# Moving the input loads and the stores behind the first group's stack on SyncE, and splitting the stack's wait

## Chip, cores and metric

The kernel runs on one core of one Trainium2 chip. The metric is the device time of one execution in microseconds (us), here the median of three.

## What is computed

One cross-attention layer with a feed-forward part, for 8 batches of 512 rows of width 256, 16 heads of width 16:

```python
q = (query @ Wq + bq)      # query: x;  key and values: ctx_1024
k = (key @ Wk + bk)
v = (values @ Wv + bv)
scores = einsum('bhqd,bhkd->bhqk', q, k) / sqrt(16)
scores = where(j < i, scores, -1e30)          # strictly earlier keys; row 0 gives 0
ctx = einsum('bhqk,bhkd->bhqd', softmax(scores), v)
x = layer_norm(query + ctx @ Wo + bo) ; out = layer_norm(x + relu(x @ W1 + b1) @ W2 + b2)
```

## The kernel before

Each float32 product is made from parts. Weights and activations of the linear layers are split in a high and a low float32r part and multiplied three times (line 906). For the scores, Q and K are split in three bf16 parts each, high, middle and low, in the tile qk_part: ScalarE writes the high part (line 680, semaphore qk_hi), VectorE the rest (line 830), ScalarE the middle part (line 705, qk_mid), GpSimd the low part (line 556, qk_lo). Each of the four pieces of a batch (K0, K1, Q0, Q1) adds one to each of the three semaphores, and Q1 is the last.

The **stack** puts six pairs of these parts under each other, 16 rows for each pair, so that one matmul over 96 rows gives a head's scores. The pairs are listed in Q_PARTS and K_PARTS: pair 0 is high with high, pairs 1 to 3 need high and middle parts, pairs 4 and 5 need a low part. The 16 heads make four groups of four. For a group g there are 12 DMAs from qk_part to qk_stack (line 454), six for the heads with e = 0 and six for those with e = 1, of 64 KB each. All stand in one queue, SyncE's (SP in the trace). Two semaphores for each group, stack_loaded[g][0] and [1], count them.

The batches run in repetitions rep from -1 to 9, and each repetition has four rounds r, one for a group. A round has ten slots. In a slot TensorE computes scores for the maxima of a later group (units n0 to n9, line 928; n0 waits for stack_loaded with e = 0 and n2 for that with e = 1) and transposed scores for the softmax (scores_T, line 947). VectorE adds the mask and takes the maxima (line 762). At the end of a group's maxima, the step mT transposes them on TensorE (line 983), and ScalarE and VectorE (lines 671 and 822) make the tile shift; SyncE loads it under the stack with two DMAs (line 461), and the round that uses the group's scores_T waits for it. Other steps (V, oT, AT, aW, yT, h, z) fill the slots in an order written out by hand in the tables FIRST, MAIN, NEXT and LAST.

SyncE's order in a repetition is the function iteration in block.sync. In round r = 0, 2 and 3 it first loads the stack of a group and then the shift. In round r = 1 it does the shift first, then load_inputs (x_in and c_in of a later batch, 512 KB each, lines 441 and 442), then the two stores of a finished batch (line 509, each behind a wait for z_ready), and then the stack of group 0 of the next batch. That stack waits for the middle part of Q1. SyncE does all this in program order, so whatever waits there holds what is behind it. Repetition -1 has only the projections and the maxima of groups 0 and 1 of batch 0, after SyncE has issued all weight, bias and row loads.

Of the kernel before, what the change touches and what calls it, by code (L numbers as in the profile page):

```python
# [19 lines left out]
BATCHES, S, D, H, DK, FF = 8, 512, 256, 16, 16, 1024  # L20
# [7 lines left out]
SLOTS = 10  # L28
# [8 lines left out]
Q_PARTS = (0, 0, 1, 1, 0, 2)  # L37
K_PARTS = (0, 1, 0, 1, 2, 0)
# [200 lines left out]
def round_of(rep, name):  # L239

    return next(r for r, n in scratch_order(rep) if n == name)


def batch_of(r, step):

    kind = step.split()[-1] if step.split()[0] in ("mid", "last") else step
    if kind in ("hi c", "lo c", "hi x", "lo x"):
        return 2 if r >= 2 else 1
    if kind[0] in "KQ":
        return 1  # L250
    if kind in UNITS:
        return 0 if r < 2 else 1
    if kind[0] == "V" or kind.startswith("keep") or kind == "pv0":
        return 0
    if kind == "mT":
        return 1 if r == GROUPS - 1 else 0
    if kind in ("oT", "o", "pv13", "pv2"):
        return -1 if r == 0 else 0
    if kind[0] == "z" or "2" in kind or kind.startswith("out"):
        return -1 if r >= 2 else -2  # L260
    return -1


def live(rep, off):
    return 0 <= rep + off < BATCHES
# [15 lines left out]
def bass_xattn(nc, x_T_in, c_T_in, x, Wq, bq, Wk, bk, Wv, bv, Wo, bo, ln1_g, ln1_b, W1, b1, W2, b2, ln2_g, ln2_b, out):  # L281
# [8 lines left out]
    with ExitStack() as stack:  # L290
        def sb(name, shape, dt):
            return stack.enter_context(nc.sbuf_tensor(name, shape, dt))
# [4 lines left out]
        def sem(name):  # L297
            return stack.enter_context(nc.semaphore(name))
# [6 lines left out]
        qk_stack = sb("qk_stack", [P, 2, GROUPS, GH, S], bf16)  # L305
# [10 lines left out]
        qk_part = sb("qk_part", [P, 6, KD, S], bf16)  # L316
# [54 lines left out]
        stack_loaded = [[sem(f"stack_loaded{g}_{e}") for e in range(2)] for g in range(GROUPS)]  # L371
# [5 lines left out]
        st_full, exp_done = sem("st_full"), sem("exp_done")  # L377
# [6 lines left out]
        qk_hi, qk_mid, qk_lo = sem("qk_hi"), sem("qk_mid"), sem("qk_lo")  # L384
# [15 lines left out]
        pool_passed, dve_passed, sp_passed = sem("pool_passed"), sem("dve_passed"), sem("sp_passed")  # L400

        def after(eng, semaphore, count):

            if count > 0:
                eng.wait_ge(semaphore, count)
# [10 lines left out]
        def wait_released(eng, it, rep, r, name):  # L416
            bank, count = use(it, rep, r, name)
            eng.wait_ge(scr_free[bank], count + 1)

        def iterations(eng, iteration):  # L420
            for rep in range(-1, BATCHES + 2):
                iteration(rep, rep)

        def y_of(rep, off):
            return y_last if rep + off == BATCHES - 1 else y
# [4 lines left out]
        def steps_of(engine, rep, r, s):  # L430

            return [step for step in plan(rep)[engine][r].get(s, []) if live(rep, batch_of(r, step))
                    and not (step[:2] in ("hi", "lo") and rep + batch_of(r, step) == 0)]

        block = stack.enter_context(nc.Block())


        @block.sync
        def _(sp):
            def load_inputs(b):  # L440
                sp.dma_start(x_in[:], x_cols[b]).then_inc(x_loaded, 16)
                sp.dma_start(c_in[:], c_cols[b]).then_inc(c_loaded, 16)

            def load_stack(b, g):


                for e in range(2):
                    rows = slice(DK * (2 * g + e), DK * (2 * g + e + 1))
                    for i, (pq, pk) in enumerate(zip(Q_PARTS, K_PARTS)):
                        if e == 0 and i == 0:  # L450
                            sp.wait_ge(qk_mid, 4 * (b + 1))
                        if e == 0 and i == 4:
                            sp.wait_ge(qk_lo, 4 * (b + 1))
                        sp.dma_start(qk_stack[DK * i:DK * (i + 1), :, g, 2 * e:2 * e + 2, :].rearrange(  # L454
                                         "p a h n -> p a (h n)"),
                                     qk_part[rows, pq:pk + 4:pk + 3 - pq, :, :].rearrange("p a c n -> p a (c n)"))\
                          .then_inc(stack_loaded[g][e], 16)

            def load_shift(g, parity):
                for part in range(2):  # L460
                    sp.dma_start(q_stack[STACK + part:STACK + part + 1, g, :, :].rearrange(
                                     "o h (t n) -> o (h t) n", t=QT), shift[:, parity, part, :])\
                      .then_inc(shift_loaded[g], 16)

            def load_weight(i, dram):
                sp.dma_start(WEIGHTS[i][0], dram.rearrange("(k p) n -> p k n", p=P)).then_inc(weight_loaded[i], 16)

            sp.dma_start(c_in[:], c_cols[0]).then_inc(c_loaded, 16)
            load_weight(0, Wk)
            sp.dma_start(x_in[:], x_cols[0]).then_inc(x_loaded, 16)  # L470
            load_weight(1, Wq)
            with nc.allow_non_contiguous_dma(reason="a few hundred biases and gains, one per partition"):
                for col, vec in ((bk_col, bk), (bq_col, bq)):
                    sp.dma_start(col[:], vec.rearrange("(k p) -> p k", p=P)).then_inc(bias_loaded, 16)
                for i, dram in ((2, Wv), (3, Wo), (4, W1), (5, W2)):
                    load_weight(i, dram)
                for col, vec in ((g1_col, ln1_g), (b1n_col, ln1_b), (b1_col, b1)):
                    sp.dma_start(col[:], vec.rearrange("(k p) -> p k", p=P)).then_inc(const_loaded, 16)
            for row, vec in ((bv_row[:], bv), (bo_row[:], bo), (g1_row[:], ln1_g), (b1n_row, ln1_b), (b2_row[:], b2),
                             (g2_row[:], ln2_g), (b2n_row[:], ln2_b)):  # L480
                sp.dma_start(row, vec.rearrange("(o n) -> o n", o=1).broadcast_to([P, D])).then_inc(const_loaded, 16)

            def iteration(it, rep):
                for r in range(GROUPS):
                    n = 4 * it + r

                    off, g = (0, 3) if r == 0 else (1, r - 1)
                    if live(rep, off) and r != 1:
                        after(sp, st_full, SLOTS * n)
                        sp.sem_inc(sp_passed)  # L490
                        load_stack(it + off, g)
                    if live(rep, batch_of(r, "mT")):
                        wait_released(sp, it, rep, r, "mT")
                        load_shift((r + 1) % GROUPS, (r + 1) % 2)
                    if r == 0 and live(rep, -1):
                        if rep == BATCHES:
                            sp.wait_ge(x_lo, LO_PIECES * BATCHES)
                        elif live(rep, -2):
                            wait_released(sp, it, rep, round_of(rep, "z3"), "z3")
                        sp.dma_start(y_of(rep, -1)[:], x_rows[it - 1]).then_inc(res_loaded, 16)  # L500
                    if r == 1 and live(rep, 2):
                        if live(rep, 1):
                            sp.wait_ge(x_lo, LO_PIECES * (it + 2))
                            sp.wait_ge(c_lo, LO_PIECES * (it + 2))
                        load_inputs(it + 2)
                    if r == 1 and live(rep, -2):
                        for u in range(2):
                            sp.wait_ge(z_ready, QT * (it - 2) + 2 * u + 2)
                            sp.dma_start(out_rows[it - 2][:, 2 * u:2 * u + 2, :], z[:, 2 * u:2 * u + 2, :])\
                              .then_inc(stored, 16)  # L510
                    if live(rep, off) and r == 1:
                        after(sp, st_full, SLOTS * n)
                        sp.sem_inc(sp_passed)
                        load_stack(it + off, g)

            iterations(sp, iteration)
            sp.wait_ge(stored, 32 * BATCHES)

# [558 lines left out]
```

## Time and profile before

| | us |
|---|---|
| median of 3 runs | 627.86 (626.98 to 628.28) |
| the profiled execution | 627.98 |
| its span | 626.3 |
| TensorE busy | 568.8 (91%) |
| VectorE busy | 457.5 (73%) |
| ScalarE busy | 363.2 (58%) |
| GpSimd busy | 324.3 (52%) |

The span is what the trace covers; the execution's own time is 1.7 us longer. Busy shares are means over the whole span: they don't say which stretch is bound by which engine. SyncE's DMA issues aren't counted as busy; in the timeline they stand as SPq. Their length is the time until the queue took the transfer, not the transfer itself. A bracket at the end of a timeline row is the engine's idle time before it and what ended it.

### The profile page before, as it was taken

The numbers are of one execution on the slowest core, as the hardware profiler recorded it, in microseconds if no ns is written. First come the engines' busy times: TensorE is split into PE (matmuls) and PEld (weight loads), VectorE is DVE, ScalarE is ACT, GpSimd is POOL, SyncE is SP. The second block draws the span as 40 slices with busy tenths as digits, with TensorE's granted clock in tenths as the row PEclk, the third lists the DMA queues.
The fourth block names the chain that finished last, engine by engine and source line by source line (L and its number), as shares of the span: only waits on it lengthen the run. The fifth ranks groups of instructions, "written<-read, shape, count | busy, mean of one in ns | idle before, by whom it ended". The sixth has DMA issues, their size and how long they took to land.

```text
span 626.3 us, 12291 instructions
## 1 busy us (share of the span) xinstructions
PE 568.8 (91%) x4076; PEld 384.1 (61%) x4076; DVE 457.5 (73%) x1607; ACT 363.2 (58%) x647; POOL 324.3 (52%) x441
## 2 busy tenths in 40 slices
PE   6178979999999999999998999999999999899795
PEld 3115435656875677747775677647765676566675
DVE  2286877887789777987789777986789758833845
ACT  4403756778366863778366753778366844684260
POOL 6642514744386634953485535851494525434753
PEclk8657989999999999999999999999999999989999
DMA  8764454353216323353216413443315312100001
GB/s 263 164 104 67 108 92 73 108 97 52 38 50 158 60 40 73 123 94 51 49 40 165 68 30 80 125 80 51 53 52 102 62 30 64 43 27 1 18 17 35
DMA packets 39007, 47.10 MB, mean 75 GB/s; under 512 B 11168, under 2 KB 22304, under 8 KB 38944
## 3 DMA queue, kind: packets, MB, share of 16 engines
q1 hardware_dynamic: 38944, 46.31, 35.1%
q8 instruction: 33, 0.54, 0.3%
q14 instruction: 30, 0.25, 0.1%
HBM read 16.65 MB, written 4.19 MB: 33 GB/s over the span
## 4 chain that ended last, share of the span: by engine, by line
PE 61%; DVE 14%; SPq 11%; issue 5%; DMA 3%; ACT 3%; POOL 1%; ACTq 0%; POOLq 0%; DVEq 0%
PE scratch L906 37%; SPq L454 10%; PE o_ps L964 8%; PE scores_T L947 7%; PE scores L928 7%; DVE scores L762 4%; PE scratch L971 2%; DVE stat L780 2%; ACT x_T_hi L699 1%; DVE maxima L762 1%; DMA qk_stack<-shift 1%; DMA probs<-in_L_xattn_Wq_dram 1%; DVE y L794 1%; DMA qk_stack<-qk_part 1%; DVE hid_lo L858 1%
## 5 line engine op out<-in xcount | busy, mean ns | idle before, releaser
L762 DVE CUSTOM_DVE_ANT_0 scores<-scores,mask 128x384 f32<-128x384 f32 (+3 forms) x512 | 239.5, 513 | 66.8 <-PE scores L928 65.4
L660 ACT ACTIVATE probs<-scores_T 128x512 f32<-128x512 f32 x320 | 181.1, 597 | 118.8 <-PE scores_T L947 115.0
L542 POOL TENSOR_SCALAR_AFFINE_SELECT probs<-probs 128x512 f32<-128x512 f32 x128 | 80.8, 643 | 188.0 <-ACT probs L660 188.0
L928 PE MATMUL scores<-qk_stack 96*128 96x384 bf16 (+3 forms) x512 | 124.2, 315 | 22.4 <-DMA qk_stack<-qk_part 16.7
L947 PE MATMUL scores_T<-qk_stack 98*128 98x384 bf16 (+3 forms) x512 | 119.2, 306 | 6.5 <-DMA qk_stack<-shift 5.0
L928 PEld LDWEIGHTS scores<-qk_stack 96*128 96x128 bf16 x512 | 39.9, 99 | 82.2 <-DVE maxima L762 32.0
L964 PE MATMUL o_ps<-probs,v_aug 128*32 128x512 f32 (+3 forms) x1024 | 85.7, 443 | 0.0
L906 PE MATMUL scratch<-w_hi,hid_hi 128*128 128x256 f32 x256 | 75.3, 294 | 1.4 <-ACT hid_hi L699 1.4
L947 PEld LDWEIGHTS scores_T<-qk_stack 98*128 98x128 bf16 x512 | 41.6, 99 | 52.7 <-issue 21.3
L906 PE MATMUL scratch<-w_lo,hid_hi 128*128 128x256 f32 x256 | 72.4, 283 | 0.0
L906 PE MATMUL scratch<-w_hi,hid_lo 128*128 128x256 f32 x256 | 72.2, 282 | 0.0
L762 DVE DVE_READ_ACCUMULATOR2_ANT maxima<- 128x1 f32 x512 | 71.9, 140 | 0.0
L816 DVE TENSOR_TENSOR hid_lo<-whole,hid_hi 128x512 fp32r<-128x512 f32 x64 | 49.1, 775 | 25.9 <-ACT hid_hi L699 25.7
L561 POOL TENSOR_TENSOR rstd<-ve,minus_half 128x1 f32<-128x1 f32 (+1 forms) x49 | 29.9, 610 | 70.2 <-DVE ve L789 70.2
L906 PE MATMUL scratch<-x_T_hi,w_hi 128*128 128x512 f32 x128 | 58.9, 460 | 5.7 <-DVE x_T_lo L816 5.5
L698 ACT ACTIVATE whole<-scratch,b_col 128x512 f32<-128x512 f32 x64 | 44.1, 689 | 21.1 <-PE scratch L906 17.3
L906 PE MATMUL scratch<-x_T_lo,w_hi 128*128 128x512 f32 x128 | 51.3, 401 | 0.0
L906 PE MATMUL scratch<-x_T_hi,w_lo 128*128 128x512 f32 x128 | 51.3, 401 | 0.0
L906 PEld LDWEIGHTS scratch<-w_hi,hid_hi 128*128 128x128 f32 x256 | 48.9, 191 | 3.4 <-ACT hid_hi L699 1.8
L906 PEld LDWEIGHTS scratch<-w_lo,hid_hi 128*128 128x128 f32 x256 | 48.9, 191 | 0.2
L906 PEld LDWEIGHTS scratch<-w_hi,hid_lo 128*128 128x128 f32 x256 | 48.9, 191 | 0.0
L964 PEld LDWEIGHTS o_ps<-probs,v_aug 128*32 128x32 f32 x1024 | 24.8, 109 | 32.5 <-issue 29.7
(120 smaller groups left out, 1054.6 us busy)
## 6 DMA issues: line engine op xcount, KB each, us to landing
qk_stack<-qk_part SPq DMA_DIRECT2D x384, 64.0 KB, 2.4
c_in<-in_ctx_T_dram SPq DMA_DIRECT2D x8, 512.0 KB, 5.1
x_in<-in_x_T_dram SPq DMA_DIRECT2D x8, 512.0 KB, 4.0
out_dram<-z SPq DMA_DIRECT2D x16, 256.0 KB, 3.7
y<-in_x_dram SPq DMA_DIRECT2D x7, 512.0 KB, 3.4
probs<-in_L_xattn_W_dram SPq DMA_DIRECT2D x1, 1024.0 KB, 9.9
v_aug<-in_L_xattn_W_dram SPq DMA_DIRECT2D x1, 1024.0 KB, 12.3
qk_stack<-shift SPq DMA_DIRECT2D x64, 4.0 KB, 1.7
```

Of the source, the lines that this page charges most:

```text
L454: sp.dma_start(qk_stack[DK * i:DK * (i + 1), :, g, 2 * e:2 * e + 2, :].rearrange("p a h n -> p a (h n)"), qk_part[rows, pq:pk + 4:pk + 3 - ...
L542: nc.gpsimd.affine_select(out=part, in_=part, compare_op=ALU.is_gt, fill=0.0, base=0, pattern=[[0, GH], [1, P]], channel_multiplier=-1).th ...
L561: nc.gpsimd.tensor_tensor(rstd[:, lo:hi], ve[:, lo:hi], minus_half[:, 0:hi - lo], ALU.pow).then_inc(done, 1)
L660: nc.scalar.activation(dst, bank, ACT.Exp, scale=SCALE).then_inc(exp_done, 1)
L698: nc.scalar.activation(whole[:, j % 2, :], src, **how)
L762: last = nc.vector.tensor_tensor_reduce(bank[:, at:at + w], bank[:, at:at + w], earlier, 1.0, LOWEST, ALU.add, ALU.max, top[:, h, qt:qt + 1])
L780: last = nc.vector.bn_stats(stat[:, t, :], rows[:, t, :])
L816: nc.vector.tensor_tensor(lo[:, k, :], whole[:, j % 2, :], hi[:, k, :].bitcast(fp32), ALU.subtract).then_inc(whole_lo, 1)
L906: last = nc.tensor.matmul(dst, lhs[a][k], rhs[b][k], start=(k == 0 and i == 0), stop=(k == chunks - 1 and i == 2))
L928: last = nc.tensor.matmul(bank[:, at:at + w], q_stack[0:STACK, g, h, P * qt:P * qt + P], k_stack[0:STACK, g, h, 0:w], start=True, stop=True)
L947: last = nc.tensor.matmul(bank[:, at:at + S - P * kt], k_stack[0:SHIFTED, r, h, P * kt:P * kt + P], q_stack[0:SHIFTED, r, h, P * kt:S], st ...
L964: last = nc.tensor.matmul(o_ps[32 * j:32 * j + 32, P * kt:S], v_aug[:, kt, head, :], probs[:, j, SEG[kt]:SEG[kt] + S - P * kt], start=(kt ...
```

## The change

In load_stack, the two DMAs of pair 0 (e = 0 and e = 1) come first, behind a wait for qk_hi. Then comes the wait for qk_mid and the other ten, with the wait for qk_lo before pair 4 of each e. In round r = 1, load_stack comes directly behind the shift, and load_inputs and the stores behind it.

```diff
+        def load_product(queue, g, e, i):
+            pq, pk = Q_PARTS[i], K_PARTS[i]
...
             def load_stack(b, g):
+                sp.wait_ge(qk_hi, 4 * (b + 1))
                 for e in range(2):
-                    rows = slice(DK * (2 * g + e), DK * (2 * g + e + 1))
-                    for i, (pq, pk) in enumerate(zip(Q_PARTS, K_PARTS)):
-                        if e == 0 and i == 0:
-                            sp.wait_ge(qk_mid, 4 * (b + 1))
-                        if e == 0 and i == 4:
+                    load_product(sp, g, e, 0)
+                sp.wait_ge(qk_mid, 4 * (b + 1))
+                for e in range(2):
+                    for i in range(1, 6):
+                        if i == 4:
                             sp.wait_ge(qk_lo, 4 * (b + 1))
-                        sp.dma_start(qk_stack[DK * i:DK * (i + 1), :, g, 2 * e:2 * e + 2, :].rearrange(
+                        load_product(sp, g, e, i)
...
                         sp.dma_start(y_of(rep, -1)[:], x_rows[it - 1]).then_inc(res_loaded, 16)
+                    if live(rep, off) and r == 1:
+                        after(sp, st_full, SLOTS * n)
+                        sp.sem_inc(sp_passed)
+                        load_stack(it + off, g)
                     if r == 1 and live(rep, 2):
...
                               .then_inc(stored, 16)
-                    if live(rep, off) and r == 1:
-                        after(sp, st_full, SLOTS * n)
-                        sp.sem_inc(sp_passed)
-                        load_stack(it + off, g)
```

On SyncE at the start of the program (repetition -1), before: the last row load (b2n_row), the inputs of batch 1, then the stacks of groups 0, 1 and 2.

```order
L481 DMA b2n_row<-in_L_xattn_ln_b_dram 128x256
L441 DMA x_in<-in_x_T_dram 128x2x512 [waits c_lo,x_lo]
L442 DMA c_in<-in_ctx_T_dram 128x2x512
L454 DMA qk_stack<-qk_part 16x2x1024 [waits qk_mid]
L454 DMA qk_stack<-qk_part 16x2x1024 x3
L454 DMA qk_stack<-qk_part 16x2x1024 [waits qk_lo]
L454 DMA qk_stack<-qk_part 16x2x1024 x7
```

The same place with the change:

```order
L487 DMA b2n_row<-in_L_xattn_ln_b_dram 128x256
L439 DMA qk_stack<-qk_part 16x2x1024 [waits qk_hi]
L439 DMA qk_stack<-qk_part 16x2x1024
L439 DMA qk_stack<-qk_part 16x2x1024 [waits qk_mid]
L439 DMA qk_stack<-qk_part 16x2x1024 x2
L439 DMA qk_stack<-qk_part 16x2x1024 [waits qk_lo]
L439 DMA qk_stack<-qk_part 16x2x1024 x4
L439 DMA qk_stack<-qk_part 16x2x1024 [waits qk_lo]
L439 DMA qk_stack<-qk_part 16x2x1024
L449 DMA x_in<-in_x_T_dram 128x2x512 [waits c_lo,x_lo]
L450 DMA c_in<-in_ctx_T_dram 128x2x512
```

Both input loads have moved from ahead of the twelve stack DMAs of group 0 to behind them, and the first two of the twelve no longer wait for the middle parts.

On SyncE in round 1 of repetition 2, the first with stores, before: shift, inputs, stores, stack.

```order
L461 DMA qk_stack<-shift 1x16x128 [waits scr_free0]
L461 DMA qk_stack<-shift 1x16x128
L441 DMA x_in<-in_x_T_dram 128x2x512 [waits c_lo,x_lo]
L442 DMA c_in<-in_ctx_T_dram 128x2x512
L509 DMA out_dram<-z 128x2x256 [waits z_ready] x2
L454 DMA qk_stack<-qk_part 16x2x1024 [waits st_full,qk_mid]
L454 DMA qk_stack<-qk_part 16x2x1024 x3
```

The end of that place with the change, and the first DMA of the next stack (group 1):

```order
L439 DMA qk_stack<-qk_part 16x2x1024 [waits qk_lo]
L439 DMA qk_stack<-qk_part 16x2x1024
L449 DMA x_in<-in_x_T_dram 128x2x512 [waits c_lo,x_lo]
L450 DMA c_in<-in_ctx_T_dram 128x2x512
L519 DMA out_dram<-z 128x2x256 [waits z_ready] x2
L439 DMA qk_stack<-qk_part 16x2x1024 [waits st_full,qk_hi]
```

Four large transfers and the waits for z_ready now stand between the stacks of groups 0 and 1.

## Rows read from the trace of the kernel before

**Rows 1.** The page, chain that ended last, shares of the span by line

```profile
PE scratch L906 37%; SPq L454 10%; PE o_ps L964 8%; PE scores_T L947 7%; PE scores L928 7%; DVE scores L762 4%; PE scratch L971 2%; DVE stat L780 2%; ACT x_T_hi L699 1%; DVE maxima L762 1%; DMA qk_stack<-shift 1%; DMA probs<-in_L_xattn_Wq_dram 1%; DVE y L794 1%; DMA qk_stack<-qk_part 1%; DVE hid_lo L858 1%
```

**Rows 2.** Timeline of SP to 140 us: start, length, queue, line, transfer, count

```profile
19.30 0.38 SPq L441 DMA_DIRECT2D x_in<-in_x_T_dram  x1
19.72 0.47 SPq L442 DMA_DIRECT2D c_in<-in_ctx_T_dram  x1
21.23 26.70 SPq L454 DMA_DIRECT2D qk_stack<-qk_part  x36
47.98 1.22 SPq L461 DMA_DIRECT2D qk_stack<-shift  x2
...
100.25 7.68 SPq L454 DMA_DIRECT2D qk_stack<-qk_part  x12
```

**Rows 3.** Timeline of all engines, 11 to 52 us

```profile
19.04 0.67 ACT L680 ACTIVATE qk_part<-scratch,bq_col 128x512 bf16<-128x512 f32 x1
...
20.58 0.63 ACT L705 ACTIVATE qk_part<-rest 128x512 bf16<-128x512 f32 x1 [0.87 <-DVE rest L830]
...
32.28 1.04 PE L928 MATMUL scores<-qk_stack 96*128 96x512 bf16 x2 [13.92 <-DMA qk_stack<-qk_part]
...
43.33 0.27 DVE L822 SCALAR_TENSOR_TENSOR shift<-scratch,shift 16x128 bf16<-16x128 f32 x1
...
50.43 0.59 PE L947 MATMUL scores_T<-qk_stack 98*128 98x512 bf16 x1 [2.35 <-DMA qk_stack<-shift]
...
51.48 0.70 DVE L762 CUSTOM_DVE_ANT_0 scores<-scores,mask 128x512 f32<-128x512 f32 x1 [2.48 <-PE scores L928]
```

**Rows 4.** DMA issues at 18.7 to 20.2 us: count, size, us from issue to landing

```profile
b2n_row<-in_L_xattn_ln_b_dram SPq DMA_DIRECT2D x1, 128.0 KB, 7.9
c_in<-in_ctx_T_dram SPq DMA_DIRECT2D x1, 512.0 KB, 10.9
```

**Rows 5.** Stretches: length; PE, PEld, DVE, ACT, POOL busy; clock; DMA share; GB/s

```profile
32.30:50.40 18.10, 11.94 (x33) 2.34 (x33) 15.34 (x65) 1.21 (x2) 5.38 (x8) 0.50 0.59 96
50.40:54.40 4.00, 3.97 (x15) 3.15 (x16) 1.51 (x4) 1.19 (x2) 0.00 (x0) 0.50 0.59 97
54.40:60.00 5.60, 5.33 (x40) 3.12 (x38) 4.35 (x17) 3.49 (x7) 2.62 (x4) 1.00 0.43 75
...
89.20:95.40 6.20, 6.20 (x29) 2.32 (x29) 4.00 (x13) 2.53 (x5) 0.63 (x1) 0.50 0.63 102
```

**Rows 6.** Timeline of SP, 68 to 100 us, repetition 0, rounds 1 and 2

```profile
70.87 15.89 SPq L454 DMA_DIRECT2D qk_stack<-qk_part  x24
86.80 1.22 SPq L461 DMA_DIRECT2D qk_stack<-shift  x2
```

**Rows 7.** Timeline of PE, repetition 0, first instruction of round 3

```profile
89.18 0.61 PE L947 MATMUL scores_T<-qk_stack 98*128 98x512 bf16 x1 [2.15 <-DMA qk_stack<-shift]
```

**Rows 8.** Timeline of SP: round 1's shift of repetitions 2 to 5, and repetition 2

```profile
188.28 1.14 SPq L461 DMA_DIRECT2D qk_stack<-shift  x2
190.61 1.51 SPq L509 DMA_DIRECT2D out_dram<-z  x2
192.33 16.85 SPq L454 DMA_DIRECT2D qk_stack<-qk_part  x24
209.22 1.22 SPq L461 DMA_DIRECT2D qk_stack<-shift  x2
215.03 8.61 SPq L454 DMA_DIRECT2D qk_stack<-qk_part  x12
...
258.25 1.14 SPq L461 DMA_DIRECT2D qk_stack<-shift  x2
327.50 1.14 SPq L461 DMA_DIRECT2D qk_stack<-shift  x2
397.11 1.14 SPq L461 DMA_DIRECT2D qk_stack<-shift  x2
```

**Rows 9.** Timeline of PE, repetition 4, round 2

```profile
343.15 0.61 PE L928 MATMUL scores<-qk_stack 96*128 96x512 bf16 x2 [0.77 <-DMA qk_stack<-qk_part]
```

More of the change, by code:

```diff
@@ L433, in steps_of @@
                     and not (step[:2] in ("hi", "lo") and rep + batch_of(r, step) == 0)]
+        def load_product(queue, g, e, i):
+            pq, pk = Q_PARTS[i], K_PARTS[i]
+            rows = slice(DK * (2 * g + e), DK * (2 * g + e + 1))
+            queue.dma_start(qk_stack[DK * i:DK * (i + 1), :, g, 2 * e:2 * e + 2, :].rearrange("p a h n -> p a (h n)"),
+                            qk_part[rows, pq:pk + 4:pk + 3 - pq, :, :].rearrange("p a c n -> p a (c n)"))\
+                 .then_inc(stack_loaded[g][e], 16)
         block = stack.enter_context(nc.Block())
@@ L444, in load_stack @@
             def load_stack(b, g):
+                sp.wait_ge(qk_hi, 4 * (b + 1))
                 for e in range(2):
-                    rows = slice(DK * (2 * g + e), DK * (2 * g + e + 1))
-                    for i, (pq, pk) in enumerate(zip(Q_PARTS, K_PARTS)):
-                        if e == 0 and i == 0:
-                            sp.wait_ge(qk_mid, 4 * (b + 1))
-                        if e == 0 and i == 4:
+                    load_product(sp, g, e, 0)
[3 more added lines that the diff above has]
+                        if i == 4:
                             sp.wait_ge(qk_lo, 4 * (b + 1))
-                        sp.dma_start(qk_stack[DK * i:DK * (i + 1), :, g, 2 * e:2 * e + 2, :].rearrange(
-                                         "p a h n -> p a (h n)"),
-                                     qk_part[rows, pq:pk + 4:pk + 3 - pq, :, :].rearrange("p a c n -> p a (c n)"))\
-                          .then_inc(stack_loaded[g][e], 16)
+                        load_product(sp, g, e, i)
             def load_shift(g, parity):
```

## The prediction

> **What bounds the kernel now.** I read the chain that ended last first. TensorE holds most of it, but 10% stands on SP at line 454 [rows 1]: the issuing of stack DMAs, about 60 us in which nothing is computed that the end waits for. So I then looked at SP's timeline for the places where the chain runs through it, and at the waits of TensorE there.
>
> The largest is the start. TensorE ends the projections of batch 0 and then sits 13.92 us until the stack of group 0 has landed at 32.28 [rows 3]. SP issues two input loads at 19.30 and 19.72, then waits for the middle part of Q1 (ScalarE's 0.63 us from 20.58, so 21.21), and then issues 36 stack DMAs in 26.70 us and, only behind them, the two shift DMAs at 47.98 [rows 2, 3]. TensorE's first scores_T waits for that shift, 2.35 us, until 50.43. The shift's data was written long before, at 43.60 (43.33 + 0.27), and VectorE, done with its maxima, idles 2.48 us before 51.48 [rows 3]. So what ends last at 50.43 is the number and length of SP's issues, not the data and not the transfers: the DMA engines are 0.59 busy from 32.3 to 50.4 [rows 5].
>
> An undisturbed stack takes 7.68 us for 12 issues, 0.64 each, its waits included [rows 2]. 36 would take 23.0; the 26.70 hold 3.7 of stall. I put that on the two input loads and the row loads ahead of them, which fill the queue: c_in landed 10.9 us after its issue, and the last row load, b2n_row, 7.9 [rows 4].
>
> The second place is repetition 0: 24 issues (groups 0 and 1 of batch 1) take 15.89 us from 70.87, the shift follows directly at 86.80, and TensorE waits 2.15 us for it [rows 6, 7]. The third is small: in repetition 4 TensorE waits 0.77 us for the stack of group 0 [rows 9]. From round 1's shift to the next one the repetitions last 69.97, 69.25 and 69.61 us [rows 8]; 69.25 is the length in which the stack doesn't hold anything, so the longer ones have 0.72 and 0.36 to give.
>
> **The change, part by part.** *Start, SP's chain.* The pair-0 DMAs wait for the high parts alone; Q1's was done at 19.71 (19.04 + 0.67) [rows 3]. Two issues of 0.64 end at 21.0, inside the wait that ends at 21.21, so they leave the chain. Behind 21.23 stand 34 issues instead of 36: 34 x 0.64 = 21.8. The two input loads, which were hidden ahead of that wait, now stand in the chain: 0.38 + 0.47 and their gaps, 1.0. If no stall is left, the shift is issued at 21.23 + 21.8 + 1.0 = 44.0 instead of 47.98: **-3.9 us**. The bounds: if all 3.7 of stall stay, the gain is 0.2; more than 3.9 isn't there, since issues don't get shorter. I take 3.9, because the 1 MB comes behind group 0, when the row loads have landed (18.75 + 7.9 = 26.7), and in repetition 0 the same 1 MB ahead of 24 stack DMAs left them at 15.89 / 24 = 0.66 each [rows 6].
>
> *What is late next there.* TensorE must be done with the maxima of groups 0 and 1 by then. Group 0's first half now stands directly behind b2n_row, landed at 26.7. When queued closely, stack DMAs land some 0.4 apart (an estimate from the DMA share: 0.59 of 0.64 is 0.38). The first half is complete with the seventh DMA issued, 26.7 + 7 x 0.4 = 29.5 against 32.28: 2.8 earlier, less if they land wider apart; I use 2.5. So VectorE's maxima end 2.5 earlier; the shift's data at 41.1 is well ahead of 44.0, and VectorE's idle 2.48 at 51.48 covers the 1.4 by which it gains less than SP. If that cover were gone, the gain would be 2.5.
>
> *Repetition 0.* Behind the middle part at 70.84 stand 22 issues, 14.1, and two input loads, 1.0: the shift at 86.0 instead of 86.80, **-0.7** (bounds 0 and 0.8: the 1 MB may hold up the 12 issues behind it). It all comes on top, because TensorE waits there for 2.15.
>
> *Repetitions 1 to 6.* Group 0's stack is complete two issues, 1.3 us, after less; in those with stores it also loses the stall from 1.5 MB ahead of it: from 192.33 to the shift at 209.22 there are 16.9 us for 24 issues, 1.5 over 24 x 0.64 [rows 8]. Only 0.72 + 0.36 = 1.1 of TensorE's time hangs on it; bounds 0 and 1.1, taken **-0.5**, since the next wait (VectorE's y steps) is close behind the 0.77 and repetition 2 need not owe all of its 0.72 to the stack.
>
> *Moved past the inputs and stores.* Behind them are now group 1's twelve DMAs and round 2's shift. In repetition 2 group 1's issues would start at 192.33 + 10 x 0.64 + 1.0 + 1.0 (stores) = 200.7 and end at 208.4, with the 1.5 of stall now here, 209.9; shift landed 2.4 later (50.43 - 47.98) at 212.3. It is needed at round 3, at 215.03 [rows 8]. Nothing, with 2.7 to spare. The inputs are used a round or more later; the stores' z_ready waits no longer hold a stack. The stack order (e = 0 complete with the seventh issue, not the sixth) costs the other 24 stacks 0.64 where they are awaited a round later: nothing. Two more satisfied waits per stack: nothing in the 0.64. Pair 4 is one issue nearer to the middle part, at worst 0.6 of waiting for the low part: taken as 0.
>
> Sum: 3.9 + 0.7 + 0.5 = **5.1 us**. Against the profiled execution's 627.98 that gives 622.9; its time is 0.12 above the median of the runs, 627.86, so I forecast **622.8**.
>
> **A rule against this sum.** The rows show 0.64 of SP's time for an issue whose transfer keeps the DMA engines busy for 0.38. The Trainium skill, "DMA: Bandwidth & Descriptors", section "Issuing engines are not separate DMA queues", says that the time on the sequencer to start a DMA is usually small relative to the DMA itself. By that, the shift's landing would be set by the bytes ahead of it, which don't change. The trace doesn't agree; rival 1 prices it.
>
> **Rivals.** *1. Transfers are the limit.* 36 stacks and 1 MB stand ahead of the shift before and after; if their transfer sets its landing, nothing moves: 627.9. Against it: 0.59 busy [rows 5]. Chance 0.05.
>
> *2. The stall moves with the inputs.* The 3.7 of stall is due to any 1 MB in the queue and falls on group 1's issues instead. Left: 0.2 + 0.7 + 0.5 = 1.4, so 626.4. For it: the stores' and inputs' 1.5 us in repetition 2. Against: repetition 0 has the loads and no stall. Chance 0.10.
>
> *3. TensorE's clock at the start.* It is at 0.50 (1.2 GHz) from 32.3 to 54.4, and TensorE was 3.97 of 4.00 busy in the last 4.0 before it rose to 1.00 (2.4 GHz) [rows 5]. I assumed that the rise comes as long after the first scores_T as now. If it stays at 54.4, 3.9 us more work run at half clock, 1.9 lost: 624.7. Chance 0.10. The Trainium skill, "TensorE: Matmul & The Clock Gate", part 1, says that the point of the rise varies from run to run of one kernel; the trace of one execution can't show that.
>
> *4. The dip in repetition 0 goes.* After the 2.15 wait the clock is 0.50 from 89.2 to 95.4, all 6.20 busy [rows 5, 7]. Should the shorter wait spare it, up to 3.1 come back: 619.7. Chance 0.08.
>
> *5. Slower.* In the five repetitions with stores, 1.5 MB now stand ahead of round 2's shift. It decides from 2.7 us beyond the 212.3 above. If it landed as late as c_in did, 10.9 after issue instead of 2.4, it would be 8.5 - 2.7 = 5.8 late; at half of that, 2.9 x 5 = 14.5 lost, and with 5.1 won, 637. Against it: c_in had a megabyte right ahead of it, the shift has twelve stack DMAs paced at 0.64 in between, in which the DMA engines catch up. Chance 0.04.
>
> **How the numbers follow.** The forecast has 0.63. Its own range is 621.5 to 625.0 (the small terms at their bounds, and the start at 2.5 if VectorE's cover goes). 619.8 to 625.4 takes in rivals 3 and 4 and leaves out 1, 2 and 5, 0.19. About 0.2% is what a measurement can tell from no change, 1.3 us; rival 2 at 626.4 is just beyond it. Faster: 0.63 + 0.10 + 0.10 + 0.08 = 0.91; within 0.2%: 0.05; slower: 0.04.
>
> **What would show it.** SP's timeline: two stack DMAs at 19.7, ten from 21.2, each 0.64, inputs at 27.6, the shift at 44.0. TensorE's first maxima scores at 29.5 to 30, its first scores_T at 46.5. In repetition 0 TensorE's wait for the shift stays, about 2. In repetition 4 the 0.77 is gone. I would be wrong if issues of more than 1 us stand at the start (rival 2), if the first scores_T waits for VectorE, or if round 3 of the later repetitions begins with a wait for the shift.

## The result

| | us |
|---|---|
| the changed kernel, median of 6 runs | 622.77 (621.88 to 623.92) |
| the kernel before, the 6 runs beside it | 627.51 (626.98 to 628.28) |
| ratio, 95% interval | 0.9918 (0.9901 to 0.9934) |
| profiled execution, changed | 623.92, span 622.2 |

The forecast was 622.8 and 5.1 us won, from a median before of 627.86; with six runs that median is 627.51, and 4.7 us were won. The profiled execution of the changed kernel is the slowest of its six, so its span shows 4.1.

On the page of the changed kernel, the chain that ended last, shares by line (compare [rows 1]):

```profile
PE scratch L912 36%; PE o_ps L970 7%; PE scores_T L953 7%; SPq L439 7%; PE scores L934 7%; DVE scores L768 6%; PE scratch L977 2%; DVE stat L786 2%; ACT x_T_hi L705 2%; DVE maxima L768 1%; DVE y L800 1%; DVE x_T_lo L822 1%; DVE hid_lo L864 1%; DMA probs<-in_L_xattn_Wq_dram 1%; DVE rest L836 1%
```

SP's stack issues (now line 439) are down from 10% of the chain to 7%. SP's timeline to 140 us, changed kernel (start, length, queue, line, transfer, count; compare [rows 2, 6]):

```profile
20.08 7.83 SPq L439 DMA_DIRECT2D qk_stack<-qk_part  x12
28.02 0.52 SPq L449 DMA_DIRECT2D x_in<-in_x_T_dram  x1
28.58 0.48 SPq L450 DMA_DIRECT2D c_in<-in_ctx_T_dram  x1
29.18 15.32 SPq L439 DMA_DIRECT2D qk_stack<-qk_part  x24
44.55 1.22 SPq L467 DMA_DIRECT2D qk_stack<-shift  x2
...
65.98 8.67 SPq L439 DMA_DIRECT2D qk_stack<-qk_part  x12
74.76 0.52 SPq L449 DMA_DIRECT2D x_in<-in_x_T_dram  x1
75.33 0.48 SPq L450 DMA_DIRECT2D c_in<-in_ctx_T_dram  x1
75.92 7.59 SPq L439 DMA_DIRECT2D qk_stack<-qk_part  x12
83.56 1.22 SPq L467 DMA_DIRECT2D qk_stack<-shift  x2
```

And the changed kernel's waits for these transfers, timeline of all engines and of PE (compare [rows 3, 7]):

```profile
20.93 0.63 ACT L711 ACTIVATE qk_part<-rest 128x512 bf16<-128x512 f32 x1 [0.87 <-DVE rest L836]
...
29.66 1.03 PE L934 MATMUL scores<-qk_stack 96*128 96x512 bf16 x2 [11.04 <-DMA qk_stack<-qk_part]
...
40.34 0.27 DVE L828 SCALAR_TENSOR_TENSOR shift<-scratch,shift 16x128 bf16<-16x128 f32 x1
...
47.01 0.58 PE L953 MATMUL scores_T<-qk_stack 98*128 98x512 bf16 x1 [1.91 <-DMA qk_stack<-shift]
...
48.05 0.70 DVE L768 CUSTOM_DVE_ANT_0 scores<-scores,mask 128x512 f32<-128x512 f32 x1 [2.05 <-PE scores L934]
...
85.94 0.61 PE L953 MATMUL scores_T<-qk_stack 98*128 98x512 bf16 x1 [2.97 <-DMA qk_stack<-shift]
```

At the start all 36 stack issues stand at 0.64 us, without one of the long ones. The shift goes out at 44.55 instead of 47.98, and TensorE's first maxima scores begin at 29.66, its scores_T at 47.01. In repetition 0 the wait for the shift has not become shorter but longer, 2.97 against 2.15.

Two profiles of each kernel (the second ones are from the experiments below) put the time where it went. All values are starts of a repetition's first scores_T (of its weight load, 0.03 us ahead of the first matmul shown above), or differences of them; the last row is from there to the start of the last instruction. Repetition 0 has four rounds, and round 0 is its first.

| us | before | before_again | after | after_again | difference, first and second pair |
|---|---|---|---|---|---|
| first scores_T | 50.40 | 50.65 | 46.98 | 46.36 | -3.4, -4.3 |
| repetition 0 | 49.79 | 49.30 | 49.72 | 50.66 | -0.1, +1.4 |
| repetition 1 | 64.42 | 64.47 | 64.45 | 64.42 | 0.0, -0.1 |
| repetition 2 | 70.08 | 70.04 | 69.27 | 69.27 | -0.8, -0.8 |
| repetitions 3 to 6 | 277.27 | 276.96 | 277.04 | 277.02 | -0.2, +0.1 |
| the rest | 114.26 | 114.36 | 114.69 | 112.35 | +0.4, -2.0 |

### The profile page after: what moved, and what is told of

Its sections match the earlier page's. It is cut to its first block, busy times and chain, and to the rows that moved or that the text cites. A ratio compares the mean times of both kernels' runs of the same rounds, so it can differ in the third digit from the quotient of the medians.

```text
span 622.2 us, 12291 instructions
## 1 busy us (share of the span) xinstructions
PE 568.1 (91%) x4076; PEld 384.1 (62%) x4076; DVE 457.4 (74%) x1607; ACT 363.5 (58%) x647; POOL 324.9 (52%) x441
## 4 chain that ended last, share of the span: by engine, by line
PE 60%; DVE 19%; SPq 8%; issue 6%; ACT 3%; DMA 2%; POOL 1%; ACTq 0%; POOLq 0%; DVEq 0%
PE scratch L912 36%; PE o_ps L970 7%; PE scores_T L953 7%; SPq L439 7%; PE scores L934 7%; DVE scores L768 6%; PE scratch L977 2%; DVE stat L786 2%; ACT x_T_hi L705 2%; DVE maxima L768 1%; DVE y L800 1%; DVE x_T_lo L822 1%; DVE hid_lo L864 1%; DMA probs<-in_L_xattn_Wq_dram 1%; DVE rest L836 1%
## 5 line engine op out<-in xcount | busy, mean ns | idle before, releaser
L822 DVE TENSOR_TENSOR hid_lo<-whole,hid_hi 128x512 fp32r<-128x512 f32 x64 | 48.5, 766 | 26.3 <-ACT hid_hi L705 26.2
```

The lines of the kernel that those rows point to most:

```text
L822: nc.vector.tensor_tensor(lo[:, k, :], whole[:, j % 2, :], hi[:, k, :].bitcast(fp32), ALU.subtract).then_inc(whole_lo, 1)
```

## The experiments

Ratios are to the kernel before on the same chip, with 95% intervals of 0.14% to 0.28% each way, so differences of less than 2 us between two of them are read from the profiles. before_again has one run, 627.64 us, and serves for its profile alone.

| kernel | median us | ratio |
|---|---|---|
| e1_split_only | 627.97 | 0.9995 (0.9975 to 1.0015) |
| e2_move_only | 625.76 | 0.9965 (0.995 to 0.9979) |
| e3_start_only | 623.38 | 0.9931 (0.9907 to 0.9955) |
| e4_six_tiny | 624.87 | 0.9947 (0.9928 to 0.9966) |
| e5_one_large | 625.4 | 0.9938 (0.9914 to 0.9962) |
| e6_shift_between | 620.25 | 0.9849 (0.9821 to 0.9877) |
| e6_again | 622.55 | 0.9899 (0.9876 to 0.9921) |
| e7_between_start | 621.87 | 0.9901 (0.988 to 0.9923) |
| after_again | 622.2 | 0.9916 (0.9892 to 0.994) |
| e8_scalar_start | 624.58 | 0.9953 (0.9934 to 0.9972) |
| e9_scalar_both | 626.39 | 0.997 (0.9947 to 0.9994) |

The theory to be tested: the start ends when SP has issued everything ahead of the shift, and the order matters through the number of issues behind the middle part and through the stall of a full queue. The rival: the transfers' bytes set the landing.

**The two halves of the change.** e1_split_only puts the stack of round 1 back behind inputs and stores:

```diff
-                    if live(rep, off) and r == 1:
-                        ...
-                        load_stack(it + off, g)
                     if r == 1 and live(rep, 2):
...
+                    if live(rep, off) and r == 1:
+                        ...
+                        load_stack(it + off, g)
```

> Only the split of the stack's wait, inputs and stores ahead of the stack as before. By my account (SP's issues and the stall of a full queue): at the start the pair-0 issues begin behind c_in (20.2) and end at 21.5, so 34 issues stand behind that instead of 36 behind 21.2, and the 3.7 us of stall stay: the first shift 1.0 us earlier, about 47.0. In repetition 0 the pair of issues begins at about the middle part's end: 0.2 earlier. Later repetitions 0.2 in all. Sum 1.4 us less than before, ratio 0.998. If transfers set the end (rival 1): no change, ratio 1.000.

e2_move_only keeps the move and takes back the split:

```diff
-                sp.wait_ge(qk_hi, 4 * (b + 1))
-                for e in range(2):
-                    load_product(sp, g, e, 0)
                 sp.wait_ge(qk_mid, 4 * (b + 1))
                 for e in range(2):
-                    for i in range(1, 6):
-                        if i == 4:
+                    for i in range(6):
+                        if e == 0 and i == 4:
```

> Only the move, with the old order inside the stack (all twelve behind the middle part). By my account: 36 issues of 0.64 and 1.0 us of input issues behind 21.2, no stall: first shift at 45.3, 2.6 us earlier than before. In repetition 0 the two input issues now stand in the chain ahead of the shift: 1.0 us later than before. Later repetitions 0.4 less. Sum 2.0 us less than before, ratio 0.997. Together with the split alone (1.4) that is less than the whole change, because the split pays for the inputs' place in the chain. By rival 1: ratio 1.000.

SP's timeline of e1_split_only:

```profile
20.79 0.47 SPq L450 DMA_DIRECT2D c_in<-in_ctx_T_dram  x1
21.39 27.31 SPq L439 DMA_DIRECT2D qk_stack<-qk_part  x36
48.74 1.22 SPq L467 DMA_DIRECT2D qk_stack<-shift  x2
```

and of e2_move_only:

```profile
19.67 7.74 SPq L439 DMA_DIRECT2D qk_stack<-qk_part  x12
27.52 0.52 SPq L449 DMA_DIRECT2D x_in<-in_x_T_dram  x1
28.09 0.47 SPq L450 DMA_DIRECT2D c_in<-in_ctx_T_dram  x1
28.68 15.54 SPq L439 DMA_DIRECT2D qk_stack<-qk_part  x24
44.26 1.22 SPq L464 DMA_DIRECT2D qk_stack<-shift  x2
```

With the split alone the 36 issues take 27.31 us, 4.3 over 23.0: the stall stays with the inputs ahead (the first issue alone took 2.72). With the move alone they are clean, and the shift leaves at 44.26, as early as in the changed kernel. So the start's gain is the move's. What the split adds there depends on the execution: the middle part of Q1 was ready at 19.64 in these two profiles and in before_again, at 19.75 in after_again, but at 21.21 and 21.56 in the first two. When it is early, SP comes to the stack hardly sooner than that: the two early issues saved 0.3 in after_again (19.47 against 19.75) and nothing in e1_split_only, whose stack begins behind the inputs at 21.39. Where the split does pay is repetition 0: with the move alone its round 2, which holds the wait for the shift, takes 13.83 us, against 12.37 and 12.67 before and 12.71 and 12.89 in the changed kernel. The split pays there for the inputs' new place, as I had written for it. The split alone gained 0.3 us by its ratio where 1.3 was expected; its interval of 0.2% holds both, and the same spread of the start may explain the rest, which is not shown. In its profile round 2 of repetition 0 takes 13.08. By the ratios the split gives 0.3, the move 2.2 and the two together 5.1 and 5.3. About 1.1 of the excess is round 2 of repetition 0; the rest is within the intervals.

**Where the move matters.** e3_start_only moves inputs and stores only in repetition -1 (both conditions on r == 1 get "and rep == -1" or "and rep > -1").

> Split everywhere, inputs and stores moved behind the stack at the start alone (repetition -1); from repetition 0 on they stand ahead of it as before. By my account the start is as in the changed kernel (first shift 3.8 us earlier than before, counted from the middle part of Q1), and nearly the whole change is there: in repetition 0 the inputs' 1.0 us and the pair's 1.3 end about 1.0 us behind the middle part, and then 22 issues follow, so the shift comes at the same distance as with the move. Sum 4.0 to 4.7 us less than before, ratio 0.9925 to 0.9936. If the move in the repetitions with stores matters: 1 us or more above the changed kernel.

0.9931 lies in the stated band. Repetitions 2 to 6 take 69.25 to 69.27 us each although the stores stand ahead of the stack again; before, repetition 2 took 70.08 and 70.04. So for that repetition either half of the change is enough (e1_split_only: 69.25, though there repetitions 3 and 5 take 69.78 and 69.46, which is not found elsewhere). Repetition 4's 69.61 was 69.27 in before_again: chance.

**Issues or bytes.** e4_six_tiny adds six DMAs with 1.5 KB in all ahead of the first shift:

```diff
+                    if rep == -1 and r == GROUPS - 1:
+                        for i in range(6):
+                            cols = slice(64 * (i % 3), 64 * (i % 3 + 1))
+                            sp.dma_start(y[0:1, i // 3, cols], x_rows[0][0:1, i // 3, cols]).then_inc(probe, 16)
                     if live(rep, batch_of(r, "mT")):
```

> The changed kernel with six DMAs of 256 bytes, issued at the start between group 2's stack and the first shift, into rows of y that nothing uses yet. If the number of issues sets the shift (my account): 6 x 0.6 = 3.6 us later, first scores_T at about 50.6 instead of 47.0, and the whole time 3.6 above the changed kernel, 1.1 below before (ratio 0.998). If the bytes set it (rival 1): no change against the changed kernel, ratio 0.9918.

Its SP timeline:

```profile
28.52 15.39 SPq L440 DMA_DIRECT2D qk_stack<-qk_part  x24
43.95 1.95 SPq L502 DMA_DIRECT2D y<-in_x_dram  x6
45.95 1.20 SPq L468 DMA_DIRECT2D qk_stack<-shift  x2
```

The shift leaves 2.0 us later than in after_again, behind 1.5 KB, and the first scores_T starts at 48.36 instead of 46.36. That is the issues' time and not the bytes'. The whole time is 0.30% above the two measurements of the changed kernel, 1.9 us, which fits but has an interval nearly as wide. I had priced the six at 0.6 each; they took 0.33.

e5_one_large adds one 512 KB load behind the two input loads:

```diff
                         load_inputs(it + 2)
+                        if rep == -1:
+                            sp.dma_start(y[:], x_rows[0]).then_inc(probe, 16)
```

> The changed kernel with one more load of 512 KB at the start, right behind the two input loads and ahead of group 1's stack. By the account of issues: 0.5 us later at the first shift, its bytes vanish in the DMA engines' idle time; ratio to before 0.9926. If the bytes ahead of the shift set it (rival 1): 512 KB at the rate of the input loads is 1.3 us later. If 1.5 MB in the queue stall the issues behind it as they did in repetition 2 before (rival 2): two stack issues of over 1 us in group 1's stack and the shift 1.5 to 2 us later, ratio 0.995.

Its SP timeline, whole and cut to the two long issues:

```profile
29.23 0.47 SPq L520 DMA_DIRECT2D y<-in_x_dram  x1
29.82 17.08 SPq L440 DMA_DIRECT2D qk_stack<-qk_part  x24
46.95 1.22 SPq L468 DMA_DIRECT2D qk_stack<-shift  x2
...
33.64 1.31 SPq L440 DMA_DIRECT2D qk_stack<-qk_part  x1
34.99 1.44 SPq L440 DMA_DIRECT2D qk_stack<-qk_part  x1
```

24 issues took 17.08 instead of 15.32: 1.7 of stall with 1.5 MB ahead, none with 1 MB. That is rival 2's mechanism, found at half a megabyte more than the change puts there. The added load came in 1 KB packets and the two input loads in 2 KB ones, so it doubled the packets ahead from 512 to 1024; whether bytes or packets decide isn't separated. The ratio, 0.9938, lies between the 0.9926 and the 0.995 expected and can't tell them apart.

**Chance or not.** after_again and before_again are the two kernels unchanged.

> The changed kernel once more, for the spread of the start from one execution to the next and for a comparison on the same chip as the following three. My account: from SP's first stack issue to the first shift 24.5 us again (36 issues and two input loads), ratio to before 0.992 plus or minus 0.002, repetition 0 as long as before within 0.5 if the issue that stalled for 1.57 us beside an instruction fetch stands there again; 0.7 shorter if it was chance.

> The kernel before once more, for its profile alone. By my account 26 to 28 us again from SP's first stack issue to the first shift, with three or four issues of over 1 us among the 36, and repetitions 2 and 4 longer than 69.25 us if the stack of group 0 is late in them by construction; 69.25 if that was one execution's chance.

The long issue in repetition 0 stands again in after_again, in group 0's stack, and one in before_again in the same group (1.33 us), where the first profile of before has one of 1.00. In the changed kernel the DMA view of that moment (70.9 to 71.9 us) shows beside the stack's packets one of another queue:

```profile
q1 hardware_dynamic: 75, 0.09, 55.9%
q8 instruction: 1, 0.02, 8.2%
```

and SP's timeline at 71.5 us one issue of

```profile
71.17 1.57 SPq L439 DMA_DIRECT2D qk_stack<-qk_part  x1
```

Such 16 KB packets of instructions come 33 times in an execution of either kernel, and of the issues of over 0.8 us that no large load explains most begin within 1 us of one. In repetition 0 it is regular: in each of the 14 profiles one such packet comes there, between 71.0 and 80.2 us, and SP's issue beside it is 0.4 to 1.3 us longer than its neighbours. That the packet causes the stall was not tried.

Such a packet also stands where repetition 2 loses its 0.8 in both profiles of the kernel before. That loss is not a wait for the stack. It comes at the repetition's end, where TensorE waits for the shift of round 0 of repetition 3:

```profile
234.69 0.39 PE L947 MATMUL scores_T<-qk_stack 98*128 98x512 bf16 x1 [0.55 <-DMA qk_stack<-shift]
```

The DMA view of before from 231.0 to 232.5 us, around that shift's issue, has

```profile
q8 instruction: 1, 0.02, 5.4%
qk_stack<-shift SPq DMA_DIRECT2D x2, 4.0 KB, 2.6
```

and that of the changed kernel from 227.5 to 229.0 us has no packet of that queue and

```profile
qk_stack<-shift SPq DMA_DIRECT2D x2, 4.0 KB, 1.7
```

The second of the two shift DMAs lands 3.0 us after its issue in both profiles of before, and 1.7 in all twelve of the other versions and the changed kernel, where the packet comes only 0.3 to 0.6 us after repetition 3 has begun. Why it comes at another time in them isn't shown.

**Can the shift overtake?** e6_shift_between loads the shift between the halves of the stack, at the start and in round 2 of every repetition:

```diff
                         load_product(sp, g, e, i)
+                    if e == 0 and between is not None:
+                        between()
```

> The changed kernel with the shift loaded between the two halves of a stack (e = 0, shift, e = 1) at the start (group 2's stack) and in round 2 of every repetition. By my account the shift at the start leaves SP five issues (3.2 us) earlier, at about 41.4, and TensorE then starts scores_T when its maxima scores are done, at about 45.1, 1.9 us earlier than in the changed kernel. In repetition 0 the wait of 2.97 us for the shift goes; group 1's second half lands 1.3 us later there and gives about 1 us back. If the clock's dip behind that wait goes with it, up to 3 us more. Sum 3 to 6 us below the changed kernel, ratio to before 0.982 to 0.987. If the shift is not what holds TensorE there, no change against the changed kernel, 0.9918.

> The version with the shift between the halves at the start and in round 2, once more on another day's chip, to see whether it holds below the changed kernel (0.992 twice). If its 0.985 was the kernel's: 0.983 to 0.988 again. If it was the chip's or the runs' chance, and it is worth only its 1.2 to 1.8 us at the start and gives 0.5 back in batch 0: 0.989 to 0.991. In the profile: first shift 21 to 22 us after SP's first stack issue, and rounds 2 and 3 of repetition 0 together about 24 us, as in the changed kernel (23.5 to 23.9), since SP's queue is full there whatever the order.

SP's timeline of e6_again:

```profile
28.54 12.10 SPq L439 DMA_DIRECT2D qk_stack<-qk_part  x19
41.14 1.20 SPq L467 DMA_DIRECT2D qk_stack<-shift  x2
42.39 10.93 SPq L439 DMA_DIRECT2D qk_stack<-qk_part  x17
```

and PE's of e6_shift_between in repetition 0:

```profile
82.02 0.39 PE L957 MATMUL scores_T<-qk_stack 98*128 98x512 bf16 x1 [0.51 <-DMA qk_stack<-shift]
85.26 0.39 PE L938 MATMUL scores<-qk_stack 96*128 96x512 bf16 x1 [1.67 <-DMA qk_stack<-qk_part]
95.39 0.39 PE L957 MATMUL scores_T<-qk_stack 98*128 98x512 bf16 x1 [1.44 <-DMA qk_stack<-shift]
```

The shift's wait falls from 2.97 to 0.51, and 1.67 and 1.44 come for what was pushed back. In e6_again it is 1.74 for the shift, and neither of the others comes. Rounds 2 and 3 together take 24.0 and 22.7 us in the two profiles, against 23.5 and 23.9 in the changed kernel. The first ratio, 0.985, did not come again: 0.990. Both lie below the changed kernel's 0.992, so a gain is likely, but its size is open. e7_between_start does it at the start alone.

> The changed kernel with the shift between the two halves of group 2's stack at the start only; round 2 of the repetitions as in the changed kernel. If repetition 0's loss in the kernel with both places (its wait for the shift went, but waits of 1.67 us for the stack and 1.44 us for the next shift came) is due to the full issue queue: the start keeps its 1.8 us, batch 0 takes 49.7 instead of 50.2, and the ratio to the changed kernel is 0.997, to before 0.988 to 0.990.

0.9901 beside 0.9916 on the same chip can't be told apart, though scores_T starts at 45.21 instead of 46.36. The windows of the profiled execution of e7_between_start show where its earlier start went (length; PE, PEld, DVE, ACT, POOL busy; clock; DMA share; GB/s):

```profile
45.20:51.20 6.00, 6.00 (x23) 4.07 (x22) 3.22 (x13) 1.79 (x3) 0.00 (x0) 0.50 0.62 102
51.20:60.00 8.80, 8.39 (x57) 5.46 (x57) 6.50 (x27) 5.14 (x10) 4.63 (x7) 1.00 0.28 47
```

and of the changed kernel:

```profile
46.90:50.70 3.80, 3.69 (x14) 2.87 (x15) 1.52 (x4) 1.19 (x2) 0.00 (x0) 0.50 0.60 100
50.70:60.00 9.30, 8.89 (x62) 5.72 (x62) 6.30 (x26) 5.44 (x10) 4.65 (x7) 1.00 0.28 47
```

In both the clock rises from 1.2 to 2.4 GHz at about 51, whether TensorE had begun at 45.2 or at 46.9. That is no property of the version: e6_shift_between begins at 45.2 too, and there it rises at 48.5. So these windows account for two executions and not for the medians. Over 9 of the profiles, the clock's rise after the first scores_T and the length of round 0 go together:

| | rise after first scores_T, us | round 0, us |
|---|---|---|
| before_again | 3.2 | 13.68 |
| e6_shift_between | 3.3 | 13.84 |
| after | 3.7 | 13.91 |
| before | 4.1 | 14.08 |
| e5_one_large | 4.2 | 14.13 |
| e3_start_only | 4.6 | 14.43 |
| after_again | 4.9 | 14.45 |
| e7_between_start | 6.0 | 15.09 |
| e1_split_only | 6.4 | 15.14 |

The other five profiles fit in, from 3.0 with 13.72 us (e8_scalar_start) to 6.3 with 15.24 (e9_scalar_both).

**A second issuing engine.** In e8_scalar_start ScalarE issues the e = 1 half of group 2's stack at the start:

```diff
+        def by_scalar(b, g):
+            return [(1, i) for i in range(6)] if (b, g) == (0, 2) else []
...
                         act.wait_ge(const_loaded, 16 * 10)
+                        act.wait_ge(qk_mid, 4)
+                        act.wait_ge(qk_lo, 4)
+                        for e, i in by_scalar(0, 2):
+                            load_product(nc.scalar, 2, e, i)
```

> The changed kernel with the six e = 1 DMAs of group 2's stack at the start issued by ScalarE, which is idle then, instead of SP. If the number of issues on SP sets the shift: first shift 6 x 0.64 = 3.8 us earlier in SP's queue, then bound by its data (about 40.5), scores_T 1.8 us earlier than in the changed kernel (bound by VectorE's maxima). If the DMA engines or their order set it: no gain, since the bytes are the same. Ratio to the changed kernel 0.997.

Two rows of its PE timeline and two of its windows:

```profile
29.26 1.03 PE L942 MATMUL scores<-qk_stack 96*128 96x512 bf16 x2 [10.40 <-DMA qk_stack<-qk_part]
...
40.66 1.03 PE L942 MATMUL scores<-qk_stack 96*128 96x512 bf16 x2 [3.89 <-DMA qk_stack<-qk_part]
```

```profile
28.00:34.00 6.00, 3.60 (x9) 0.74 (x10) 3.93 (x13) 0.00 (x0) 5.94 (x3) 0.50 1.00 258
34.00:40.00 6.00, 2.25 (x8) 0.40 (x6) 3.68 (x20) 0.00 (x0) 0.86 (x2) 0.50 1.11 151
```

A miss. The DMA engines' share is 1.00 and then 1.11 (in after_again 1.07 and then 0.82), and the half that is needed last takes its part from group 1's. All 36 stack DMAs have landed at 43.90, against 45.68 in after_again, but the seven that complete group 1's first half only at 40.61, against 37.24, and TensorE waits 3.89 us for them. The shift's data is ready only at 44.0, and scores_T starts at 48.05, directly behind the last maxima scores and with no wait for the shift. So what cost time here is the order of the transfers, not their sum: SP's pace had kept them in the order of their use.

e9_scalar_both adds pairs 0 to 3 of the e = 1 half of group 0 in repetition 0 to ScalarE.

> As the kernel before, and in repetition 0 ScalarE also issues pairs 0 to 3 of the e = 1 half of group 0's stack (batch 1) behind its own middle part of Q1. SP's chain to the shift of round 2 gets four issues (2.5 us) shorter, so TensorE's wait of 3 us there shrinks to 0.5; since SP then stays ahead in rounds 2 and 3, nothing is given back. Batch 0 takes 47.2 us instead of 49.7, and up to 3 us less again if the clock's dip behind the wait goes. ScalarE loses about 4 x 0.1 to 0.6 us in round 1. Ratio to the changed kernel 0.990 to 0.994. If repetition 0 is bound elsewhere: 0.997.

A miss too: TensorE's wait for the shift in repetition 0 is 1.4 us, but it waits 3.9 us for ScalarE's exponentials, which stand behind the four issues, and repetition 0 takes 54.34 us.

## Why the prediction was right, point by point

- **Start, 3.9.** Measured 3.4 and 4.3 in the two pairs; counted from the middle part of Q1 to the shift's issue it is 3.8 and 4.4. The step held in its parts: 36 clean issues (7.83 + 15.32 instead of 26.70), two input issues, 1.0, in the chain. e4 and e5 confirm the account: issues shift the end, and a stall needs more in the queue than the change leaves there. What I had not seen is that the middle part of Q1 varies by 2 us, so that the split's 1.3 is sometimes 0.3; the stall before is larger then (4.8 us in before_again: 27.77 for 36), which the move takes away all the same.
- **What is late next.** First maxima scores at 29.66 (forecast 29.5 to 30), shift's data at 40.6 (41.1), VectorE's idle time of 2.48 down to 2.05: the cover held. In after_again it was 0.81, and TensorE's wait for the shift 0.67, so there little more was to be had.
- **Repetition 0, 0.7. This term failed.** From the middle part to the shift it was 15.96 us before (70.84 to 86.80) and 16.30 after (67.26, where ScalarE's copy ended, to 83.56); in the other pair it was 16.26 and 16.48. Each of the four holds one issue lengthened beside an instruction packet, by 0.4 and 0.7 before and by 1.0 and 1.1 after. Without that they are 15.6 and 15.5 before, 15.3 and 15.4 after. So half of the gain I saw between 15.96 and my 15.1 was such an issue, which I had counted as won, and the inputs with their gaps cost 1.26 (74.66 to 75.92) instead of 1.0. The term was worth -0.1 to -0.2 without the packets and +0.3 and +0.2 with them, instead of -0.7. The repetition changed by -0.1 and, in the other pair, by +1.4, 0.8 of which is round 0 under the slower clock.
- **Repetitions 1 to 6, 0.5. The size held by luck.** Measured 1.0 and 0.8, but not for the reason I gave. Nearly all of it is repetition 2, whose 0.8 was a wait for a shift that landed late beside an instruction packet, and not the stack. The 0.36 of repetition 4, which did hold a wait for the stack [rows 9], was chance: it is absent from before_again.
- **Moved past inputs and stores.** Nothing, as forecast: in repetition 2 the shift was issued at 207.76 and the next stack, behind round 2's last scores, at 211.58. No round 3 of these repetitions waits for it.
- **The rivals.** Transfers as the limit (1) is refuted for the change by e4, but stands close behind, as e8 shows. The stall moving along (2) needs 1.5 MB (e5). The clock (3) is real, its size 1.4 us between the extremes of round 0, and it acts in every execution, not as a case of its own. The dip (4) stayed, 6.8 us long in both profiles of the changed kernel. In e4_six_tiny it lasted 3.4 us and round 3 of repetition 0 took 9.70 us instead of 10.8 to 11.0, so half the dip is worth 1.1 to 1.3 and the whole some 2 to 2.5, not 3.1. Nothing was slower (5); that rival also counts five repetitions with 1.5 MB ahead of round 2's shift, and there are four, because repetition 6 has no input loads. The wider range begins at 619.8 and so leaves rival 4's 619.7, which it is said to take in, just outside.

The start was forecast by its mechanism. That the total came out within 0.1 us is luck, because errors cancel: 0.5 and 0.3 too little in the later repetitions, 0.6 and 2.1 too much in repetition 0, a median before that lay 0.35 too high, and the clock's part at the end (the rest takes 114.69 and 112.35 us in the two profiles of the changed kernel, at a mean granted clock of 0.95 and 0.97). What stays open is the cause of the long issues and of the late shift beside instruction packets.

## What to carry to other kernels

When a chain runs through one engine's DMA issues, count the issues behind the last wait, and price each from a clean stretch; large loads that nobody awaits belong behind the awaited small ones, as long as the queue isn't filled for those that follow. A faster way to issue is no gain by itself: with a second engine issuing, later transfers overtook those needed first. And round 0 took up to 1.5 us more or less with the point at which TensorE's clock rose, so look at the clock's rise in both profiles before crediting a version with 1 or 2 us. A wait that only one profile shows, or that stands beside an instruction packet, is not yet one that the change removes.

## What the runs showed of the hardware

- An issue's price on SP goes with its shape: 0.33 us for 256 bytes in one partition (e4_six_tiny), 0.38 to 0.52 for 512 KB in 128 partitions, 0.61 for a shift DMA of 4 KB, 0.64 for a stack DMA of 64 KB in 16 partitions.
- A queue takes 1 MB of loads and 24 stack DMAs behind them without stall (15.32 us, 15.38 in after_again), and stalls by 1.7 us with 1.5 MB (17.08, e5_one_large).
- The same kernel's middle part of Q1 was ready between 19.5 and 21.8 us, and in the 14 profiles the clock rose 3.0 to 6.4 us after the first scores_T.
- About 33 instruction packets of 16 KB an execution are moved by the same DMA engines; long stack issues of up to 2.0 us (e7_between_start, at 327.95) stand beside them, and in both profiles of before a shift DMA that landed after 3.0 us instead of 1.7.
